# Mixing two tiles together behind every even tile of a fused AdaLN and MoE-LoRA feed-forward kernel

**Trace summary.** How to read it: one execution, slowest core, us unless ns; L and a number is a source line. 1 busy time by engine, 2 the same in 40 slices (tenths; PEclk the granted TensorE clock), 3 DMA queues, 4 the chain that set the end, 5 groups by cost and what they waited for, 6 DMA issues and landing times.

```text
span 175.8 us, 4039 instructions
## 1 busy us (share of the span) xinstructions
PE 165.2 (94%) x1251; PEld 160.8 (91%) x1251; DVE 150.4 (86%) x615; ACT 50.8 (29%) x139; POOL 5.9 (3%) x18
## 2 busy tenths in 40 slices
PE   6978498999999999999999999999999999999991
PEld 4767498999999999999999999999999999999980
DVE  6598889888888888898888888888889988888893
ACT  3589952122222122122221222222222222212210
POOL 7211000000000000000000000000000000000000
PEclk9999999999999999999999999999999999999997
DMA  2885001334333322232233333333222222341105
GB/s 62 227 194 135 4 0 62 119 123 121 119 119 123 122 95 98 105 115 87 99 119 119 119 119 119 119 119 119 83 104 112 102 89 108 119 119 62 63 0 179
DMA packets 15001, 18.55 MB, mean 106 GB/s; under 512 B 5672, under 2 KB 6312, under 8 KB 14992
## 3 DMA queue, kind: packets, MB, share of 16 engines
q1 hardware_dynamic: 14896, 18.45, 32.2%
q0 software_dynamic: 96, 0.00, 0.0%
HBM read 10.05 MB, written 8.39 MB: 105 GB/s over the span
## 4 chain that ended last, share of the span: by engine, by line
PE 79%; DVE 8%; ACT 6%; DMA 2%; issue 2%; SPq 1%; DVEq 0%; ACTq 0%
PE ps L605 54%; PE ps L594 15%; PE ps L615 4%; PE ps L616 4%; ACT agg_bd L296 3%; PE ps L621 2%; DMA mix_raw<-in_L_cond_weight_dram 2%; DVE xb L450 1%; ACT w_copy L284 1%; ACT y_hi L312 1%; DVE o_sb L476 1%; SPq L173 1%; PE ps L574 1%; DVE hs L461 1%; DVE ga L439 0%
## 5 line engine op out<-in xcount | busy, mean ns | idle before, releaser
L605 PE MATMUL ps<-wT_hi,y_hi 128*128 128x328 f32 (+1 forms) x256 | 49.9, 317 | 2.4 <-ACT agg_bd L296 2.2
L605 PE MATMUL ps<-wT_hi,y_lo 128*128 128x328 f32 (+1 forms) x256 | 44.8, 297 | 0.0
L605 PE MATMUL ps<-wT_lo,y_hi 128*128 128x328 f32 (+1 forms) x256 | 44.8, 297 | 0.0
L605 PEld LDWEIGHTS ps<-wT_hi,y_hi 128*128 128x128 f32 x256 | 36.5, 189 | 3.2 <-ACT agg_bd L296 2.5
L605 PEld LDWEIGHTS ps<-wT_lo,y_hi 128*128 128x128 f32 x256 | 37.8, 188 | 0.0
L605 PEld LDWEIGHTS ps<-wT_hi,y_lo 128*128 128x128 f32 x256 | 37.7, 188 | 0.0
L594 PE MATMUL ps<-agg_bd,x_sb 128*128 (+1 forms) x256 | 33.7, 275 | 0.6 <-ACT agg_bd L296 0.6
L594 PEld LDWEIGHTS ps<-agg_bd,x_sb 128*128 128x128 f32 x256 | 31.2, 191 | 1.0 <-ACT agg_bd L296 1.0
L312 ACT ACTIVATE y_hi<-ps 128x512 fp32r<-128x512 f32 x32 | 19.1, 598 | 43.3 <-PE ps L594 43.3
L450 DVE SCALAR_TENSOR_TENSOR xb<-w_sum,agg_b,x_sb 128x512 f32<-128x512 f32 x32 | 23.9, 746 | 0.0
L423 DVE TENSOR_TENSOR y_lo<-ps,y_hi 128x512 fp32r<-128x512 f32 x32 | 21.9, 683 | 1.2 <-ACT y_hi L312 1.2
(11 more groups left out here) (96 smaller groups left out, 139.0 us busy)
## 6 DMA issues: line engine op xcount, KB each, us to landing
x_sb<-in_x_dram SPq DMA_DIRECT2D x32, 256.0 KB, 2.7
out_dram<-o_sb SPq DMA_DIRECT2D x31, 256.0 KB, 2.0
w_nat<-in_L_ffn_W_base_dram SPq DMA_DIRECT2D x4, 256.0 KB, 3.7
out_dram<-o_sb SPq DMA_DIRECT2D x2, 128.0 KB, 2.0
w_sb<-in_L_cond_W_dram SPq DMA_DIRECT2D x2, 64.0 KB, 2.2
mix_raw<-in_L_cond_weight_dram SPq DMA_DIRECT2D x4, 32.0 KB
ga_nat<-in_L_ffn_A_dram SPq DMA_DIRECT2D x1, 128.0 KB
b_nat<-in_L_ffn_B_dram SPq DMA_DIRECT2D x4, 32.0 KB, 4.0
```

The source lines that it names most:

```text
L605: last = nc.tensor.matmul(out, y[:, k % 2, c], w[:, c, cols], start=(term == 0 and c == 0), stop=(term == 2 and c == C - 1))
```

**Old kernel.**

- time, median of 3 runs: 177.84 us (177.72 to 178.73)
- profiled execution: 177.57 us, span 175.8 us
- PE busy: 165.2 us (94%)
- DVE busy: 150.4 us (86%)
- ACT busy: 50.8 us (29%)
- mean granted TensorE clock: 0.994 of full speed
- mix (L594): 256 matmuls, 33.7 us busy, 275 ns each
- chain that ended last: PE 79%, DVE 8%, ACT 6%, DMA 2%

**Reference program.**

```python
def _L0_cond_ref(x, embedding, ...):
    att = softmax(mlp(embedding))                         # (128, 8)
    agg_w = jnp.einsum('bk,koi->boi', att, weight[..., 0])  # a 32x32 matrix per sample
    agg_b = att @ bias_k
    return jnp.einsum('boi,bih->boh', agg_w, x) + agg_b[:, :, None]   # the "mix"

def _L0_ffn_ref(x, W_base, gate_W, A, B):
    def _moe_lora(xf, gate_W, A, B):
        gate_probs = jax.nn.softmax(xf @ gate_W.T, axis=-1)
        weights, sel = jax.lax.top_k(gate_probs, TOP_K)
        weights = weights / jnp.sum(weights, axis=-1, keepdims=True)
        w_dense = jnp.zeros((T, E), xf.dtype).at[jnp.arange(T)[:, None], sel].add(weights)
        h = jnp.einsum('td,erd->ter', xf, A) * (w_dense[:, :, None] * SCALING)
        return jnp.einsum('ter,eor->to', h, B)
    out = xf @ W_base.T + _moe_lora(xf, gate_W, A, B)

x = x + _L0_ffn_ref(_L0_cond_ref(x, cond_128, ...), ...)
```

**Modification.** TensorE's even steps t end with the mixes of tiles t+2 and t+3, and its odd steps with none. Between the two mixes TensorE waits until `y_lo` of tile t+1 is made, since that tile's result lies in the PSUM bank that the second mix writes. `y_hi` and `y_lo` get four buffers, indexed by the tile's slot, where they had two. The order of work on ScalarE and VectorE is the same as before.

```diff
-        y_hi = sb("y_hi", [P, 2, C, P], f32r)
-        y_lo = sb("y_lo", [P, 2, C, P], f32r)
+        y_hi = sb("y_hi", [P, SLOTS, C, P], f32r)
+        y_lo = sb("y_lo", [P, SLOTS, C, P], f32r)
...
             def yhi(t, k):
 
                 act.wait_ge(mixed, t + 1)
-                nc.scalar.activation(y_hi[:, k % 2], ps[:, YT + k % 2, :].rearrange("p (c n) -> p c n", c=C),
+                nc.scalar.activation(y_hi[:, k], ps[:, YT + k % 2, :].rearrange("p (c n) -> p c n", c=C),
...
-                    yhi(t + 2, k)
+                    yhi(t + 2, (k + 2) % SLOTS)
...
-                nc.vector.tensor_tensor(y_lo[:, k % 2], ps[:, YT + k % 2, :].rearrange("p (c n) -> p c n", c=C),
-                                        y_hi[:, k % 2].bitcast(f32), ALU.subtract).then_inc(ylo_ready, 1)
+                nc.vector.tensor_tensor(y_lo[:, k], ps[:, YT + k % 2, :].rearrange("p (c n) -> p c n", c=C),
+                                        y_hi[:, k].bitcast(f32), ALU.subtract).then_inc(ylo_ready, 1)
...
-                    ylo(t + 2, k)
+                    ylo(t + 2, (k + 2) % SLOTS)
...
-                        last = nc.tensor.matmul(out, y[:, k % 2, c], w[:, c, cols], start=(term == 0 and c == 0),
+                        last = nc.tensor.matmul(out, y[:, k, c], w[:, c, cols], start=(term == 0 and c == 0),
...
                 base(t, k, out, cols, range(2, 3))
-                mix(t + 2, (k + 2) % SLOTS, turn + (1 if k >= SLOTS - 2 else 0))
+                if k % 2 == 0:
+                    mix(t + 2, (k + 2) % SLOTS, turn + (1 if k >= SLOTS - 2 else 0))
+                    pe.wait_ge(ylo_ready, t + 2)
+                    mix(t + 3, (k + 3) % SLOTS, turn + (1 if k >= SLOTS - 2 else 0))
```

**After the run.** The kernel now needs 6.7% more time.

The changed kernel takes 190.32 us (median of 4 runs, 189.27 to 190.60), the kernel before 178.12 us beside it: ratio 1.0675, 95% interval 1.0639 to 1.0712. The predicted time was 189.6 us.

The account below looks back on a forecast made before the run. The prediction took TensorE and an equally long second loop through VectorE to half_ready, 4.74 us a step, as the bound; 14 pairs x 0.84 = 11.8 us on top of 177.8 gave 189.6 us, range 187.0 to 191.5.

Parts of the forecast that it names:

- A second loop as long as TensorE's step: High half through VectorE's choose and finish to the next high half: 4.74 us, so odd steps stay that long without a mix.
- One small term: In that loop, from half_ready to the load of the next high half: 0.11 us of the 4.74 us.
- The even step takes the whole second mix: Even steps: 4.74 + 0.89, less about 0.05 of waiting, 5.58 us, with half_ready long there; a pair takes 10.32 us.
- The wait for y_lo between the mixes is free: Between the even step's two mixes: y_lo was made one VectorE step earlier, so waiting for it costs nothing.
- Fourteen pairs of an odd and an even step pay 0.84 us each, 11.8 us: Over the loop: a pair takes 10.32 instead of 9.48 us, +0.84, and 14 x 0.84 = 11.8 us.
- Step 0 pays nothing: At the start: step 0's second mix falls into step 1's 1.03 us of waiting for hs_parts, so it costs nothing.
- The rival, fewer changes between fp32 mix and fp32r matmuls: TensorE only reordered: perhaps 0.1 us a pair saved, about 176.5 us; within 1% had 4%, faster by over 1% 3%.

**Why the prediction was right, and where a step of it missed.**

The main cause: in the traced executions 11.6 of the 13.0 us that the span grew come from the loop, from TensorE waiting in every odd step for VectorE (the medians, 178.12 and 190.32 us, lie 12.2 us apart). In the kernel before, one mix (0.89 us of TensorE) filled the time until VectorE had emptied the PSUM bank that the next high half of the columns needs. The change took the mix out of the odd steps and left the end of that wait where it was, so TensorE idled about 0.82 us there, and it put the same 0.89 us on top of the even steps, where nothing was waiting. Giving the even tiles a third bank for the high half and moving VectorE's residual of odd tiles ahead of its wait, with the paired mixes kept, brought the kernel from 190.3 to 177.5 us.

- **A second loop as long as TensorE's step.** The prediction added 4.74 us from one high half through VectorE's choose, residual and finish to the next, though TensorE was busy all the time. Right: after the change the odd step, from one load of `hs_parts` (the scaled LoRA part that TensorE turns) to the next, takes 105.08 - 100.39 = 4.69 us with 0.89 us less work in it, and VectorE's 2.01 us from choose to finish are found again to the hundredth. One small term was too large: from the end of finish to the next weight load 0.11 us had been counted, and it is 0.04 us where TensorE is already idle (103.27 to 103.31), which makes the odd step 4.69 instead of 4.74 us.
- **The even step takes the whole second mix, 5.58 us, since the bank that the next high half needs is free by then.** Right: 110.67 - 105.08 = 5.59 us, and VectorE's finish ended at 107.99, 0.92 us before that high half loaded (108.91) and with no wait ahead of it. A pair was put at 10.32 us and takes 10.29.
- **The wait for y_lo between the mixes is free.** Right: the 16 weight loads stand in one group of 1.87 us.
- **Fourteen pairs of an odd and an even step pay 0.84 us each, 11.8 us.** Right: 0.83 us a pair, 11.6 us.
- **Step 0 pays nothing, since step 1 has 1.03 us of waiting to hide a mix in.** This missed in the traced execution: the turn of `hs_parts` in step 2 came 1.43 us later, of which 0.16 us had arisen before the low half of step 0. The granted clock was low just there:

```profile
20.00:26.00 6.00, 3.96 (x21) 3.96 (x22) 4.58 (x15) 3.82 (x9) 0.00 (x0) 0.73 0.00 0
```

  The timeline of the same stretch:

```profile
22.04 0.54 PEld L605 LDWEIGHTS ps<-wT_hi,y_hi 128*128 128x128 f32 x4 [2.46 <-ACT agg_bd L296]
...
24.21 2.88 PE L594 MATMUL ps<-agg_bd,x_sb 128*128 128x128 f32 x16
...
28.58 0.14 PEld L621 LDWEIGHTS ps<-ident,hs_parts 128*128 128x128 f32 x1
```

  That stretch (the columns are PE, PEld, DVE, ACT, POOL, then the granted clock, here 0.73, between the levels of 2.4 and 1.2 GHz) holds the low half of step 0, which follows 2.46 us of idle TensorE, and the two mixes behind it, which took 2.88 us. With a third PSUM bank added for the high half, the same stretch had a clock of 1.00 and the two mixes took 1.95 us:

```profile
20.00:26.00 6.00, 3.87 (x32) 3.87 (x33) 4.58 (x14) 4.41 (x10) 0.00 (x0) 1.00 0.00 0
```

  There the turn of `hs_parts` in step 1 loads 27.28 - 22.13 = 5.15 us after the low half of step 0, as in the kernel before (27.03 - 21.88 = 5.15), so at full clock the second mix of step 0 does fall into the waiting. The dip isn't made by the pairing: with only the four buffers for `y_hi` and `y_lo`, one mix a step, the clock of that stretch was 0.72. That turn then came 27.66 - 22.14 = 5.52 us after the low half, 0.37 us late with nothing left of the 1.03 us of waiting; by this estimate the dip delays TensorE by 1.40 us. The waiting hides either the dip or the second mix, but not both: 1.40 + 0.89 - 1.03 = 1.26 us is the estimate for the changed kernel, and its turn came 6.54 us after the low half (28.58 - 22.04), 1.39 us late. The Trainium skill, "TensorE: Matmul & The Clock Gate", section "What's actually happening", says that how many matmuls run slowly at a kernel's start differs from run to run. The low stretch here lies 20 us behind the start, but it differs from run to run as well: the mean clocks of the changed kernel's four runs are 0.985 to 1.000. Its two runs at 1.000 took 189.27 and 190.10 us, 11.2 and 12.0 us above the kernel before, which leaves little beside the 11.6 us of the loop; its two at 0.985 and 0.986 took 190.60 and 190.54 us.
- **The rival, fewer changes between fp32 mix and fp32r matmuls.** The prediction had allowed this 0.1 us a pair in the case that TensorE never waits. With the third bank and the moved residual together that case is there, and the pair takes 9.43 us against 9.46 in the kernel before, so 0.03 us is all that shows.

What else was thought possible: a wait for ScalarE's `y_hi`, which the profile prints for 5.2 us of weight loads. With one PSUM bank more and ScalarE untouched those waits were gone, so they were the same wait for the bank under another name. With the four buffers alone the kernel took 178.3 us, so they cost nothing that shows. VectorE's order is no gain by itself: in the kernel before, the moved residual gave 0.2%.

Behind this wait for the bank (`half_ready`) a second one stood close: with only the third bank added TensorE waited about 0.5 us a pair for `hs_parts`, and the kernel took 182.9 us. With only the residual moved it took 181.0 us, and about 0.2 us a pair of the wait for the bank stayed. Only with both was TensorE busy for all of the 120 us from 40 to 160 us. The Trainium skill, "Perfetto Trace Analysis", section "Matmul Optimizations", advises to put all eight PSUM banks to use; using the bank that the loop had left idle took the changed kernel from 190.3 to 182.9 us here, 5.9 us of it in the loop (0.42 us a pair).

**What to carry to other kernels.**

Before moving work out of a step of a fully busy engine, add up the loop that runs through the other engines and back to the wait that the moved work stood in front of: an engine without a gap may have a second loop of nearly its own length beside it, and the work that you move is then the filler. Batching two units of work alternates long and short steps; buffers and the other engines' latency must then fit the short step, not the mean. Where two lines of a profile name different releasers for one gap, look up whose data the waiting instruction reads, and add a buffer to tell them apart.

**What the runs showed of the hardware.**

- VectorE's finish may release TensorE's next weight load in 0.04 us when TensorE is already waiting (103.27 to 103.31).
- Taking a 0.74 us operation out of a VectorE chain shortened it by 0.54 us (2.01 to 1.47): it had started 0.09 us before the operation ahead of it ended and ended 0.07 us after the next had started (102.10 + 0.17 to 102.18, 102.92 to 102.85).
- The mean granted clock was 0.72 to 0.75 in the stretch from 20 to 26 us in some executions and 1.00 in others, of kernels with and without paired mixes; later, with TensorE idle 0.82 us in every pair of steps, it stayed at 1.00.
